# Down matrices stored as one run per partition, and an error table laid out by group, then scale

## What was changed

The table `errs` turns from [scale, group] to [group, scale] in each partition: the sums write it with a stride of 16 elements, and the two minima over scales read adjacent elements. In DRAM a down matrix is now held by job: each job stores its 128x2048 tile as one run per partition, and a slab's load gathers four runs of 512 elements per partition. A slab in SBUF is then ordered by job, so the down matmul reads its 512 columns as four runs of 128.

```diff
-        errs = [sb(f"errs{i}", [P, 16, JG]) for i in range(2)]
+        errs = [sb(f"errs{i}", [P, JG, 16]) for i in range(2)]
...
+            def of_depth(self, k):
+                if len(self.src.shape) == 2:
+                    return self.by_depth(D)[:, k, :]
+                return self.ap.rearrange("p (j k n) -> p k j n", j=D // P, n=P)[:, k]
...
-                        i = e.matmul(acc_bank.ap[0:T, :], x[0:n, j, :], w[0:n, j, :],
+                        i = e.matmul(acc_bank.ap[0:T, :], x[0:n, j, :], self.slab.of_depth(j)[0:n],
...
+        def stored_slab(matrix, c, stored_all):
+            src = stores[matrix].rearrange("p (j c m) -> p c j m", j=D // P, m=KC * P)[:, c]
+            return Slab(src, stored_all)
...
-                    self.store = stores[matrix][:, j * JOBW:(j + 1) * JOBW]
                 else:
                     self.load = w[j * P:(j + 1) * P, :]
-                    self.store = stores[matrix].rearrange("p (c n) -> p c n", n=D)[:, :, j * P:(j + 1) * P]
+                self.store = stores[matrix][:, j * JOBW:(j + 1) * JOBW]
...
-                e.tensor_reduce(c.job.errs[:, c.k, :], by_group(c.d), AX, ALU.add).then_inc(q_read.sem, 1)
+                e.tensor_reduce(c.job.errs[:, :, c.k], by_group(c.d), AX, ALU.add).then_inc(q_read.sem, 1)
...
-                by_scale = job.errs.rearrange("p k g -> p g k")
-                e.tensor_reduce(least, by_scale, AX, ALU.min).then_inc(in_order.sem, 1)
+                e.tensor_reduce(least, job.errs, AX, ALU.min).then_inc(in_order.sem, 1)
-                e.tensor_tensor(job.errs, job.errs, bc(least, 1, 16), ALU.is_gt).then_inc(in_order.sem, 1)
+                e.tensor_tensor(job.errs, job.errs, bc(least, 2, 16), ALU.is_gt).then_inc(in_order.sem, 1)
-                e.scalar_tensor_tensor(out=job.errs, in0=job.errs, scalar=4.0, in1=bc(consts["shrinks"][:, :], 2, JG),
+                e.scalar_tensor_tensor(out=job.errs, in0=job.errs, scalar=4.0, in1=bc(consts["shrinks"][:, :], 1, JG),
-                e.tensor_reduce(best, by_scale, AX, ALU.min).then_inc(in_order.sem, 1)
+                e.tensor_reduce(best, job.errs, AX, ALU.min).then_inc(in_order.sem, 1)
...
-                    e.dma_start(self.job.store, self.job.store_view(self.job.w)).then_inc(self.stored[0], 16)
+                    e.dma_start(self.job.store, self.job.w).then_inc(self.stored[0], 16)
...
-                      lambda c: Slab(stores["L1_pr"][:, c * SLAB:(c + 1) * SLAB], pr_done), n)
+                      lambda c: stored_slab("L1_pr", c, pr_done), n)
...
-            return Slab(stores["L2_dn"][:, c * SLAB:(c + 1) * SLAB], complete("L2_dn"))
+            return stored_slab("L2_dn", c, complete("L2_dn"))
```

More of the change, by code:

```diff
@@ L13 @@
 import itertools
+import math
 from contextlib import ExitStack
@@ L318, in __init__ @@
                 whole = place.ap
-                self.ap = (whole if src.dtype == F32 else whole.bitcast(src.dtype))[:, 0:src.shape[1]]
+                self.ap = (whole if src.dtype == F32 else whole.bitcast(src.dtype))[:, 0:math.prod(src.shape[1:])]
                 self.arrived = place.sem.mark(16)
@@ L1281, in pe @@
                     e.wait_ge(*self.bank_free)
-                w, ws = self.slab.by_depth(D), widths(self.up.n)
+                ws = widths(self.up.n)
                 if self.turn.parts:
@@ L1412, in take_set @@
                 self.set_free = [self.set.free] if self.set.free else [b.free for b in self.set.holders if b.free]
-            def store_view(self, ap):
-                return ap if self.up else ap.rearrange("p (c n) -> p c n", n=P)
         jobs = []
@@ L1761, in late_act @@
                     e.wait_ge(*self.copied)
-                    e.dma_start(self.job.store, self.job.store_view(self.job.set.sign)).then_inc(self.stored[0], 16)
+                    e.dma_start(self.job.store, self.job.set.sign).then_inc(self.stored[0], 16)
         class TernarySet:
@@ L2161, in _ @@
                     sp.wait_ge(*stored_all)
-                sp.dma_start(s.ap, s.src).then_inc(s.arrived[0], 16)
+                to = s.ap if len(s.src.shape) == 2 else s.ap.rearrange("p (j m) -> p j m", j=s.src.shape[1])
+                sp.dma_start(to, s.src).then_inc(s.arrived[0], 16)
             for other in others:
```

## What the kernel has to compute

```python
wb = w.reshape(O, I // 64, 64)
amax = jnp.max(jnp.abs(wb), axis=-1, keepdims=True)
base = jnp.maximum(amax, 1e-08) / QMAX
best_err, best_scale = inf, base
for s in SHRINKS:                      # 16 of them, 0.4 to 1.0
    scale = base * s
    deq = jnp.clip(jnp.round(wb / scale), -QMAX, QMAX) * scale
    err = jnp.sum((deq - wb) ** 2, axis=-1, keepdims=True)
    upd = err < best_err
    best_err = jnp.where(upd, err, best_err)
    best_scale = jnp.where(upd, scale, best_scale)
deq = jnp.clip(jnp.round(wb / best_scale), -QMAX, QMAX) * best_scale
...
return x @ deq.T
```

## Where the time went without the edit

| | us |
|---|---|
| median of 3 timed runs | 821.81 (819.37 to 826.15) |
| span of the profiled execution, slowest core (core 2) | 811.6 |
| spans of the other cores | 799.6 to 808.9 |
| busy: PE, DVE, ACT | 666.8, 681.9, 589.1 |
| busy share of DVE and ACT, 400 to 560 us | 145.31 and 150.39 of 160 |
| busy share of DVE and ACT, 625 to 706 us | 74.97 and 37.61 of 81 |
| granted TensorE clock, 0 to 200 us and 625 to 706 us | 0.98 and 0.81 |

### Profiler output for the unedited kernel

The page is one execution under the profiler, slowest core; times in us unless marked ns, Lnnn a source line. Parts: engine busy times, 40 slices in busy tenths (PEclk is TensorE's granted clock), DMA queues, the critical chain, the costliest instruction groups (busy, mean ns, idle before and its releaser), DMA issues.

```text
span 811.6 us, 9175 instructions; the slowest of 8 cores (799.6 to 811.6 us)
## 1 busy us (share of the span) xinstructions
PE 666.8 (82%) x3283; PEld 319.2 (39%) x3283; DVE 681.9 (84%) x925; ACT 589.1 (73%) x622; POOL 25.7 (3%) x46
## 2 busy tenths in 40 slices
PE   3997897985786679899999989667994778987788
PEld 1333442431231334353444434233453666543443
DVE  4699999999999999999979989989794998866242
ACT  3999889999889999998998998895561536310110
POOL 3500000000000000000000000000000100000000
PEclk9999999998999999999999999998997869998699
DMA  6953022360140013246446525203987954588120
GB/s 149 325 189 111 1 104 104 113 199 0 61 140 1 0 52 124 72 146 209 125 140 213 158 80 182 103 1 78 307 156 165 201 118 128 131 250 308 65 78 10
DMA packets 41469, 103.34 MB, mean 127 GB/s; under 512 B 12064, under 2 KB 25168, under 8 KB 36048
## 3 DMA queue, kind: packets, MB, share of 16 engines
q1 hardware_dynamic: 16560, 77.58, 29.1%
q10 hardware_dynamic: 20352, 19.92, 8.8%
q0 software_dynamic: 4512, 5.24, 4.5%
HBM read 96.28 MB, written 11.70 MB: 133 GB/s over the span
## 4 chain that ended last, share of the span: by engine, by line
PE 39%; DVE 35%; ACT 12%; issue 7%; DMA 5%; ACTq 0%; DVEq 0%
DVE errs L1623 14%; ACT w_err L1604 7%; PE half L1579 6%; PE half L1586 6%; PE bank L1159 6%; PE bank L1290 4%; PE bank L599 4%; ACT w_int L1541 3%; DMA L_dn_store<-w_err 2%; PE bank L1005 2%; PE half L1159 2%; DVE compact L819 2%; DMA w_nat<-in_n_L_dn 2%; PE half L1576 1%; DMA w_nat<-in_n_L_pr 1%
## 5 line engine op out<-in xcount | busy, mean ns | idle before, releaser
L1623 DVE TENSOR_REDUCE errs<-w_err 128x32 f32<-128x2048 f32 x128 | 287.4, 2279 | 22.6 <-ACT w_err L1604 22.0
L1604 ACT ACTIVATE w_err<-half 128x1024 f32<-128x1024 f32 x256 | 253.0, 1056 | 33.7 <-PE half L1586 23.2
L1541 ACT ACTIVATE w_int<-w_ratio 128x2048 uint8<-128x2048 f32 x120 | 233.8, 1949 | 3.4 <-DVE w_ratio L1499 3.4
L1579 PE MATMUL half<-w_int,w_err 128*128 128x512 fp8e4 x480 | 149.0, 393 | 50.2 <-ACT w_err L1604 49.8
L1586 PE MATMUL half<-w_int,w_err 128*128 128x512 fp8e4 x512 | 158.8, 393 | 3.2 <-DVE w_int L1550 3.2
L1579 PEld LDWEIGHTS half<-w_int,w_err 128*128 128x128 bf16 x480 | 37.0, 100 | 145.9 <-ACT w_err L1604 116.5
L1586 PEld LDWEIGHTS half<-w_int,w_err 128*128 128x128 bf16 x512 | 51.1, 100 | 74.1 <-issue 16.1
L1159 PE MATMUL bank<-slab,xT 128*80 128x352 f32 (+1 forms) x176 | 63.6, 498 | 2.4 <-ACT xT L557 1.0
L599 PE MATMUL bank<-slab,xT 128*80 128x512 f32 (+4 forms) x128 | 51.7, 535 | 4.5 <-DVE rows L663 3.7
L1005 PE MATMUL bank<-slab,oT 128*80 128x512 f32 x88 | 41.7, 596 | 2.7 <-ACT oT L929 2.7
L1290 PE MATMUL bank<-slab,hidT 128*80 128x512 f32 (+1 forms) x86 | 40.8, 593 | 0.0
(11 more groups left out here) (281 smaller groups left out, 950.7 us busy)
## 6 DMA issues: line engine op xcount, KB each, us to landing
slab<-in_moe_d SPq DMA_DIRECT2D x8, 768.0 KB, 4.4
slab<-in_moe_g SPq DMA_DIRECT2D x8, 704.0 KB, 4.1
slab<-in_moe_u SPq DMA_DIRECT2D x8, 704.0 KB, 4.3
slab<-in_L0a_wq SPq DMA_DIRECT2D x4, 1024.0 KB, 16.6
slab<-in_L0a_wo SPq DMA_DIRECT2D x4, 1024.0 KB, 6.0
slab<-in_L0f_wq SPq DMA_DIRECT2D x4, 1024.0 KB, 5.7
slab<-in_L0f_wo SPq DMA_DIRECT2D x4, 1024.0 KB, 6.0
L_pr_store<-w_nat ACTq DMA_DIRECT2D x4, 1024.0 KB, 5.9
```

Of the source, the lines that this page charges most:

```text
L1541: e.activation(c.r, c.job.v, ACT.Relu, bias=QMAX, scale=-1.0 / c.n).then_inc(q_placed.sem, 1)
L1579: e.matmul(bank, take, c.before.r[:, part].bitcast(F8), start=False, stop=True, skip_group_check=True)
L1604: e.activation(c.d[:, half * HALF:(half + 1) * HALF], halves[half][:, :], ACT.Square, bias=-c.lacks * c.n).then_inc(q_sq.sem, 1)
L1623: e.tensor_reduce(c.job.errs[:, c.k, :], by_group(c.d), AX, ALU.add).then_inc(q_read.sem, 1)
```

## Measured

Run time went down by 1.4%.

| | before | changed |
|---|---|---|
| median of the timed executions, us | 821.80 | 809.21 |
| ratio, with its 95% interval | | 0.9855 [0.9809, 0.9901] |
| span of the profiled execution, slowest core, us | 811.6 | 808.8 (core 0) |
| mean of the spans of the eight cores in it, us | 805.4 | 799.0 |
| mean start of the last minimum of the int5 stage, us | 559.2 | 555.5 |

The kernel became 12.6 us faster, by the ratio 11.9 us with an interval of 8.1 to 15.7. The two profiled executions differ by much less, 2.8 us by the slowest core and 6.4 us by the mean of the cores. That gap is the first thing to explain.

The account below looks back on a forecast made before the run. It took the chain of waits as the bound: between VectorE and ScalarE in the int5 stage, through VectorE with DMA busy in the ternary stage. 821.8 - 8.5 (store wait) - 3.5 (reductions) = 809.8 us, range 802 to 818.

Parts of the forecast that it names:

- VectorE's wait for the store of a quarter of L2_dn: Ternary stage, ahead of a mask of w_err: one-run stores land sooner, saving 8.5 of VectorE's 9.3 us idle.
- the load of the same jobs' weights: Ternary stage: weights forecast to have arrived, or nearly, by the time the L2_dn store lands, about 608 us.
- The error table: Int5 stage: two reductions per job fall from about 1.03 to 0.6 us, 7 us in eight jobs, 3.5 counted.
- No cost for the sums' strided writes: Int5 stage: sums write 32 results with a stride, 128 times; 0 to 4 us busy, likeliest none.
- L1_pr off the chain: L1_pr stores get shorter too, but lie off the chain of waits; no gain counted.
- Loads in shorter runs have slack: Down-matrix loads come in runs of a quarter of the length, with some 100 us of slack for L2_dn.
- The way to the other side: Down matmuls reading four pieces of 128 slow to half rate over some 48; about 16 us back, ending at 826.

## Afterwards

### Why the prediction was right in its time and wrong in what made it

The prediction was 809.8 us with a range of 802 to 818; measured were 809.21 us. Its sum was 8.5 us for a wait of VectorE and 3.5 us for shorter reductions. The single edits share the time out the other way round. With both down matrices stored in one run and the table as before, the kernel took 818.6 us beside 820.9, 2.3 us less (no interval); with only L2_dn so stored 817.0, 3.9 us less (ratio 0.9928 [0.9893, 0.9964]); with only the table turned 811.2, 9.8 us less (ratio 0.9876 [0.9809, 0.9944]). The main cause of the measured 12.6 us has two parts, and only one of them was forecast.

- **About 5 us: the path got shorter, mostly by the store.** On cores that keep their clock the kernel before took 803.5 us in the mean and the changed one 798.4. With only L2_dn stored in one run per partition such cores took 799.4 us, 4.1 less; with only the error table turned, 802.7, 0.8 less. These are means over cores; the slowest core can gain more. On a chip where the clock of the next point plays almost no part, the changed kernel with one job made 4 us longer still took 807.1 us beside 813.8.
- **The rest, some 7 us: cores that no longer run at 0.81 of TensorE's clock.** On three of four chips, in every execution of the kernel before, at least one pair of cores had a mean granted clock under 0.93 in place of some 0.945. The traces of five other runs have such cores, and each of them was granted 0.81 from about 572 to about 735 us of the span, wherever a core outside such a pair was granted the full clock; the one trace of the kernel before has none. It began just after TensorE had come back to the full clock from the gap that ends the int5 stage. Such a core took 814.4 us in the mean, and the time is that of the slowest core. Over every execution it was 42 pairs of 60 and 56 of 68 on two chips; with the change it was 2 of 16 on the chip of the first result and 1 of 16 on the second of those two. With only the error table turned it was 2 of 16, and the time fell by 10 us; with the same table and 0.64 us of repeated work in each job it was 42 of 48, and the gain was gone (821.9 us beside 822.9, ratio 1.0002 [0.9970, 1.0034]). So it is the time that the table saves in each job, and not its layout, that keeps the pairs at the full clock. On a chip on which the kernel before shows 3 such pairs in 44 it takes 813.8 us, 7 to 10 us less than elsewhere.

Point by point:

- *VectorE's wait for the store of a quarter of L2_dn, 8.5 of 9.3 us saved.* The mechanism was right: the stores land in 7.2 us in place of 16.7, and the wait is gone on all eight cores. The size was off: done alone for L2_dn it gave 4.1 us on cores outside the 0.81 pairs and 5.9 us by the timed ratio (3.0 to 8.8 by its interval). The 9.3 us were read on one core, while the mean of the eight was 6.7. And the load of the same jobs' weights, taken to be there "or nearly", was late on four cores, which then waited 2.6 to 7.4 us for it; on one of them that is more than the 4.7 us it had waited for the store. This is the term that was mis-sized.
- *The error table, 3.5 us at the end.* The reductions fell from 1.03 to 0.68 us, where 0.6 was forecast, and the int5 stage ended 3.7 us earlier, as expected. At the end of the kernel 0.8 us of that was left on cores outside the 0.81 pairs with the table alone. The wait for the store was then 8.1 us against 6.7: what arrives earlier waits longer there. That the table brought 10 us in time was in no step of the prediction, which had no term for the clock.
- *No cost for the sums' strided writes:* right, 2,280 ns against 2,279.
- *L1_pr off the chain:* right. Its stores fell from 5.9 to 3.9 us, and alone it made no difference that could be seen (ratio 1.0004 [0.9972, 1.0035]).
- *Loads in shorter runs have slack:* right for L2_dn (4.8 us, 4.5 before). The L1_pr slabs landed up to 9 us later on the same core, at a time when the weights for the next jobs were loading; no cost of it shows in the time.
- *The way to the other side, down matmuls at half rate from four pieces of 128:* didn't happen. The 48 bf16 ones take 379 ns before and after, the float ones 594 and 594 (core 1). Its price of 16 us doesn't follow from its figures either: half rate for 48 matmuls of 0.43 us adds 20.6 us, 24.6 with the 4 us for strided writes. The 0.43 us were those of the float matmuls in the chain at 597 us; the 48 bf16 ones keep TensorE busy for 10.9 us in all, 0.23 us each.

The hint that was missed stood in the profile before: its span was 811.6 us with every core's mean clock at 0.936 to 0.950, beside a median of 821.81, while the changed kernel's profiled execution took 810.8 us for a span of 808.8. The profiled execution of the kernel before was one without a pair at 0.81 (the 0.81 that its table has for 625 to 706 us is a mean over stretches at 0.50 and 1.00), and a sum worked out on it is worth what it says only for such executions. That the first two figures, 12.0 forecast and 12.6 measured, agree is partly luck: 12 was too much for the path, and the clock made up for it. The 12.6 is also a median with one execution of 842.2 us in it; the changed kernel's other three took 803.8 to 810.8.

Three passages of the Trainium skill bear on this. Its page "TensorE: Matmul & The Clock Gate", section "Seeing it yourself", tells of a peak-current limiter that takes a whole die to 13/16 of the clock (0.8125) once three of its cores run dense matmuls, and holds it while the load lasts. The 0.81 of these traces agrees with that figure; the extent doesn't, since here pairs of cores ran at it while the other pair of the die was at 1.00, and it ended at about 735 us with the matmuls going on, and there the measurement decides. The Trainium skill's page "SBUF — State Buffer", section "Door 1: The DMA port swizzle", says that accesses which each go to another 16-byte line of SBUF pay a penalty; by that the table's minima at a stride of 128 bytes should be slower, and the trace agrees, 1.03 against 0.68 us. For the sums, written 64 bytes apart, it shows no such penalty (2,280 against 2,279 ns). The Trainium skill's page "DMA: Bandwidth & Descriptors", section "Specifications", wants 512 bytes and more in a transfer for full rate. The 256-byte stores, 16.7 us against 7.2 in one run, agree; the 512-byte ones of L1_pr agree only in part, as they still gained 2 us from a longer run.

What stays open is what starts the 0.81 in one pair and not in another. That the end of the int5 stage alone decides is not supported by the counts: on one chip, over every execution, 6 pairs of 20 ran at 0.81 in the changed kernel with its last int5 job made 4 us longer, 6 of 16 in the changed kernel itself, and 19 of 28 in the kernel before. The times there, 817.2, 814.7 and 823.7 us, have no interval, and how the jobs before the last act was not tried one by one. How often it comes depends on the chip too, and on that chip the change gained 9.0 us where it gained 16.3 on another.

### What to carry to other kernels

Before you size anything, set the profile's span and per-core clocks beside the timed median: a gap of 10 us between them, where the profiled execution itself took only 2 us more than its span, means that the timed executions hold something the profiled one doesn't. Size a wait by all cores, not by the slowest one in one profile, and ask what arrives next once it is gone. Where pairs of cores can lose clock together, judge a small change of timing by cores at the same clock as well as by the median, and test it by putting back the time without the change.

### What the runs showed of the hardware

- A granted TensorE clock of 0.81, neither of its two levels of 1.2 and 2.4 GHz, held for pairs of cores from 571 to 574 us until 730 to 736 us, in all kernels in which it came at nearly the same time of the span. In between such a core falls to the 1.2 GHz level for some stretches, as the other cores do. The same bf16 matmul takes 436 ns at 0.81 and 379 ns at the full clock, 26 us hold 151 matmuls in place of 189, and the whole costs such a core 11 us.
- It differs from chip to chip: 42 of 60, 56 of 68, 19 of 28 and 3 of 44 pairs for the same kernel on four chips, over every execution, with medians of 820.9, 822.9, 823.7 and 813.8 us.
- A reduction over 16 neighbours of 4 bytes takes 0.68 us for 512 elements, at a stride of 128 bytes 1.03 us; a reduction's result written at a stride of 64 bytes costs nothing.
- The issue of a store of 16 pieces per partition keeps ScalarE's queue for 0.52 to 0.54 us in most cases (up to 1.21 us), that of one run for 0.33 us.
